# A second pass whose GpSimd only gathers: mix rows fetched a tile ahead, squares built on VectorE, adapter columns rounded later

## The edit

GpSimd no longer waits for the mix's rows and no longer copies them; it gathers them into one of two buffers, a tile ahead. VectorE makes the square in one product with a mask (`of_sample`). On ScalarE and VectorE `a_down(tile + 1)` moves behind `b_down(tile)`, and `act_t(tile + 1, 1)` moves ahead of the sum. The sum's two halves become one instruction over two PSUM banks, which are now allocated in pairs. TensorE runs one chunk of the third batch of `down` ahead of the mix.

```diff
         (GpSimd)
             def load_mix(t):
-                gather(mix_in[:], w_mix, row[:, t, SAMPLES + 1:], mix_ld)
-
-            def set_mix(t):
-                if t >= 1:
-                    pool.wait_ge(mix_done, t)
-                pool.wait_ge(mix_ld, 16 * (t + 1))
-                for s in range(SAMPLES):
-                    rs = slice(ROWS * s, ROWS * (s + 1))
-                    nc.gpsimd.tensor_copy(mix_raw[rs, rs], mix_in[rs, :]).then_inc(mix_set, 1)
-                pool.wait_ge(mix_set, SAMPLES * (t + 1))
+                if t >= 2:
+                    pool.wait_ge(mix_set, t - 1)
+                gather(mix_in[:, t % 2, :], w_mix, row[:, t, SAMPLES + 1:], mix_ld[t % 2])
...
-            load_mix(0)
-            set_mix(0)
+            for t in range(2):
+                load_mix(t)
...
             for t in range(1, TILES):
                 if 2 <= t + 1 < TILES:
                     load_a_down(t + 1)
-                load_mix(t)
-                set_mix(t)
-                if t + 1 < TILES:
                     load_b_down(t + 1)
+                    load_mix(t + 1)
...
         (ScalarE, tile_step)
                 if more:
-                    a_down(tile + 1, first=first)
                     act_t(tile + 1, 0, first=first)
+                    act_t(tile + 1, 1, first=first)
                 if not first:
                     h_part(tile - 1, first=second)
                 if more:
-                    act_t(tile + 1, 1, first=first)
                     act_t(tile + 1, 2, first=first)
                 b_down(tile, first=first)
+                if more:
+                    a_down(tile + 1, first=first)
                 mix(tile, first=first)
...
+            def mix_squares(tile, first=False):
+
+                dve.wait_ge(mix_ld[tile.parity], tile.of_parity(16))
+                if not first:
+                    dve.wait_ge(mix_done, tile.times(1))
+                nc.vector.tensor_tensor(mix_raw[:].rearrange("p (s n) -> p s n", s=SAMPLES),
+                                        mix_in[:, tile.parity, :].unsqueeze(1).to_broadcast([P, SAMPLES, ROWS]),
+                                        of_sample[:], ALU.mult).then_inc(mix_set, 1)
...
             def h_sum(tile):
                 dve.wait_ge(d_mm, tile.times(1, 1))
                 dve.wait_ge(x_ld[tile.parity], tile.of_parity(16))
-                for half in range(2):
-                    rows = xr[tile.parity][:, HH * half:HH * (half + 1)]
-                    last = nc.vector.tensor_tensor(rows, d_out(tile, half), rows, ALU.add)
-                last.then_inc(h_done, 1)
+                rows = xr[tile.parity].rearrange("p (a n) -> p a n", a=2)
+                nc.vector.tensor_tensor(rows, d_both(tile), rows, ALU.add).then_inc(h_done, 1)
...
         (VectorE, tile_step)
                     td_t(tile - 1)
+                mix_squares(tile, first=first)
                 if more:
-                    a_down(tile + 1)
                     act_t(tile + 1, 0)
+                    act_t(tile + 1, 1)
                 if not first:
                     h_sum(tile - 1)
                     h_part(tile - 1)
                 if more:
-                    act_t(tile + 1, 1)
                     act_t(tile + 1, 2)
                 b_down(tile)
+                if more:
+                    a_down(tile + 1)
                 if not first:
                     out_sum(tile - 1)
                 mix(tile)
...
             def tile_step(tile, second=False):        (TensorE)
-                down(tile, 0, first=second and tile.offset == 1 and False)
+                down(tile, 0)
                 adapt_down(tile - 1)
                 down(tile, 1)
+                down(tile, 2, part=slice(0, 1))
                 mix(tile - 1, first=second)
-                down(tile, 2)
+                down(tile, 2, part=slice(1, None))
```

More of the change, by code:

```diff
@@ L102, in build @@
         own = sb("own", [P, SAMPLES, 2, RANK])
+        of_sample = sb("of_sample", [P, SAMPLES, ROWS])
         of_lo = sb("of_lo", [P, 1])
@@ L123, in build @@
         mix_lo = sb("mix_lo", [P, P], F32R)
-        mix_in = sb("mix_in", [P, ROWS])
+        mix_in = sb("mix_in", [P, 2, ROWS])
         def at_part(w, tile, b):
             return w[:, tile.parity, b, 0:4 * P].rearrange("p (c n) -> p c n", n=P)
-        banks = [[ctx.enter_context(nc.psum_tensor(f"ps{s}{n}", [P, 512], F32)) for n in range(4)] for s in range(2)]
+        two_banks = [[ctx.enter_context(nc.psum_tensor(f"ps{s}{i}", [P, 2, 512], F32)) for i in range(2)]
+                     for s in range(2)]
+        banks = [[two_banks[s][n // 2][:, n % 2, :] for n in range(4)] for s in range(2)]
+        d_two = two_banks[1]
         d_banks = (banks[1][0:2], banks[1][2:4])
@@ L145, in build @@
         lo_set = sem("lo_set")
-        mix_zero = sem("mix_zero")
+        of_sample_zero = sem("of_sample_zero")
+        of_sample_set = sem("of_sample_set")
         w_hi_done = sem("w_hi_done")
@@ L172, in build @@
         bd_ld = [sem(f"bd_ld{n}") for n in range(2)]
-        mix_ld = sem("mix_ld")
+        mix_ld = [sem(f"mix_ld{n}") for n in range(2)]
         mix_set = sem("mix_set")
@@ L269, in d_out, with d_both @@
             return d_banks[tile.parity][half][:, SR:SR + HH] if tile.parity == half == 0 else d_banks[tile.parity][half][:, 0:HH]
+        def d_both(tile):
+            at, step = (0, 512) if tile.parity else (SR, 512 - SR)
+            flat = d_two[tile.parity][:].rearrange("p a n -> p (a n)")
+            return flat[:, at:at + 2 * step].rearrange("p (a n) -> p a n", a=2)[:, :, 0:HH]
         def td_out(tile):
@@ L475, in _ @@
                                     pattern=[[-1, P]], channel_multiplier=1).then_inc(consts, 1)
-            nc.gpsimd.memset(mix_raw[:], 0.0).then_inc(mix_zero, 1)
-            pool.wait_ge(mix_zero, 1)
+            pool.wait_ge(consts, 1)
             pool.wait_ge(row_done, 3)
@@ L647, in mix @@
             def mix(tile, first=False):
-                act.wait_ge(mix_set, tile.times(SAMPLES, SAMPLES))
+                act.wait_ge(mix_set, tile.times(1, 1))
                 if not first:
@@ L807, in _ @@
             nc.vector.memset(own[:], 0.0).then_inc(own_zero, 1)
+            nc.vector.memset(of_sample[:], 0.0).then_inc(of_sample_zero, 1)
+            dve.wait_ge(of_sample_zero, 1)
+            for s in range(SAMPLES):
+                nc.vector.memset(of_sample[ROWS * s:ROWS * (s + 1), s, :], 1.0).then_inc(of_sample_set, 1)
+            dve.wait_ge(of_sample_set, SAMPLES)
             dve.wait_ge(own_zero, 1)
@@ L1032, in _, with down @@
             pair_step(Step(0, last_pair))
-            def down(tile, b, first=False):
+            def down(tile, b, part=slice(None), first=False):
                 pe.wait_ge(at_done, tile.times(NS, b + 1))
@@ L1043, in down @@
                         pe.wait_ge(h_done, tile.times(1, -1))
-                for k in batches[b]:
+                for k in batches[b][part]:
                     r = chunk_rows[k]
@@ L1050, in down @@
                                                     start=(k == 0 and t == 0), stop=(k == FC - 1 and t == 2))
-                last.then_inc(dn_mm, 1)
+                if k == batches[b][-1]:
+                    last.then_inc(dn_mm, 1)
             def adapt_down(tile):
```

## The program it belongs to

```python
def lora_add(base, inp, A, B):
    Ab = A[layer_idx][lora_indices]
    Bb = B[layer_idx][lora_indices]
    t = jnp.einsum('bri,bni->bnr', Ab, inp)
    return base + jnp.einsum('bor,bnr->bno', Bb, t) * SCALE
gate = lora_add(jnp.einsum('bnh,fh->bnf', x, W_gate), x, A_gate, B_gate)   # F = 1376, rank 16
up = lora_add(jnp.einsum('bnh,fh->bnf', x, W_up), x, A_up, B_up)
act = jax.nn.silu(gate) * up
x = x + lora_add(jnp.einsum('bnf,hf->bnh', act, W_down), act, A_down, B_down)
W = weights[condition]                      # (128, 32, 32)
x = x + jnp.einsum('bct,bcd->bdt', x, W)
```

## Baseline

| | before |
|---|---|
| median of 3 runs | 1044.34 us (1035.33 to 1046.33) |
| profiled execution, its own time | 1042.55 us |
| span of its profile | 1040.7 us |
| TensorE (PE) busy | 944.3 us, 91% |
| VectorE (DVE) busy | 536.3 us, 52% |
| ScalarE (ACT) busy | 338.6 us, 33% |
| GpSimd (POOL) busy | 475.9 us, 46% |
| idle of PE ahead of the mix's first matmul (L1070), all 32 | 71.8 us |
| granted TensorE clock, mean | 0.96 |
| data moved | 154.13 MB |

### One profiled run, no edit

How to read it: one execution, slowest core, us unless ns; L and a number is a source line. 1 busy time by engine, 2 the same in 40 slices (tenths; PEclk the granted TensorE clock), 3 DMA queues, 4 the chain that set the end, 5 groups by cost and what they waited for, 6 DMA issues and landing times.

```text
span 1040.7 us, 15212 instructions
## 1 busy us (share of the span) xinstructions
PE 944.3 (91%) x5052; PEld 844.7 (81%) x5052; DVE 536.3 (52%) x946; ACT 338.6 (33%) x581; POOL 475.9 (46%) x552
## 2 busy tenths in 40 slices
PE   8699899999999999999999988787877888798786
PEld 7588788888888888888888878787877888788786
DVE  4674654555455455645545445444444444444454
ACT  4533332333233233323323223233232223332331
POOL 4423533542453354245335244654555555555551
PEclk9699999999999999999999999899999998899899
DMA  7565555455545544554554464555555555555541
GB/s 242 189 199 160 159 181 151 123 147 141 160 130 171 148 129 144 142 162 134 165 147 134 136 173 121 141 155 124 145 144 143 145 145 145 143 145 140 136 132 53
DMA packets 111417, 154.13 MB, mean 148 GB/s; under 512 B 28480, under 2 KB 82368, under 8 KB 111392
## 3 DMA queue, kind: packets, MB, share of 16 engines
q1 hardware_dynamic: 87840, 79.88, 26.9%
q0 software_dynamic: 23552, 73.95, 25.9%
HBM read 122.32 MB, written 31.46 MB: 148 GB/s over the span
## 4 chain that ended last, share of the span: by engine, by line
PE 82%; issue 8%; DMA 3%; DVE 2%; POOL 2%; ACT 1%; SPq 0%; DVEq 0%; ACTq 0%; POOLq 0%
PE ps L1048 28%; PE ps L969 14%; PE ps L968 14%; PE ps L967 14%; PE ps L988 3%; PE ps L989 3%; POOL raw L424 2%; PE ps L1070 2%; DMA raw<-in_b_all,row 2%; PE ps L1072 1%; PE ps L1071 1%; PE ps L1058 1%; PE ps L1059 1%; DMA raw<-in_w_down 1%; DVE b_gu L727 1%
## 5 line engine op out<-in xcount | busy, mean ns | idle before, releaser
L967 PE MATMUL ps<-wgu_hi,xt_hi 128*128 128x512 f32 (+2 forms) x768 | 293.9, 383 | 9.3 <-DVE wgu_lo L700 6.0
L969 PE MATMUL ps<-wgu_hi,xt_lo 128*128 128x512 f32 (+2 forms) x768 | 293.8, 382 | 0.0
L968 PE MATMUL ps<-wgu_lo,xt_hi 128*128 128x512 f32 (+2 forms) x768 | 293.6, 382 | 0.0
L424 POOL DMA_INDIRECT raw<-in_b_all,row x96 | 104.7, 1091 | 277.9 <-DVE b_gu L727 260.3
L967 PEld LDWEIGHTS ps<-wgu_hi,xt_hi 128*128 128x128 f32 x768 | 145.7, 190 | 35.7 <-DVE wgu_lo L700 4.6
L727 DVE SCALAR_TENSOR_TENSOR b_gu<-raw,of_lo,b_gu 128x1024 fp32r<-128x1024 f32 (+2 forms) x96 | 111.0, 1172 | 121.1 <-ACT b_gu L508 121.1
L508 ACT ACTIVATE b_gu<-raw 128x1024 fp32r<-128x1024 f32 (+2 forms) x128 | 111.2, 881 | 190.1 <-DMA raw<-in_b_all,row 133.0
L424 POOL DMA_INDIRECT raw<-in_agu_all,row x128 | 137.7, 1076 | 65.1 <-issue 48.7
L968 PEld LDWEIGHTS ps<-wgu_lo,xt_hi 128*128 128x128 f32 x768 | 145.6, 190 | 25.3
L969 PEld LDWEIGHTS ps<-wgu_hi,xt_lo 128*128 128x128 f32 x768 | 145.6, 190 | 24.4
L1048 PE MATMUL ps<-wd_hi,wgu_hi 128*128 128x320 f32 (+2 forms) x704 | 158.8, 308 | 3.3 <-DVE wgu_lo L700 3.3
(11 more groups left out here) (55 smaller groups left out, 939.4 us busy)
## 6 DMA issues: line engine op xcount, KB each, us to landing
turned<-blocks SPq DMA_DIRECT2D x64, 256.0 KB, 3.3
raw<-turned SPq DMA_DIRECT2D x64, 176.0 KB, 4.0
act_sb<-turned SPq DMA_DIRECT2D x64, 176.0 KB, 4.1
raw<-in_x_cols SPq DMA_DIRECT2D x16, 512.0 KB, 3.9
raw<-in_x_rows SPq DMA_DIRECT2D x32, 256.0 KB, 2.8
out<-raw SPq DMA_DIRECT2D x32, 256.0 KB, 2.3
turned<-blocks SPq DMA_DIRECT2D x32, 192.0 KB, 6.0
raw<-in_w_down SPq DMA_DIRECT2D x10, 256.0 KB, 4.8
```

The lines of the kernel that those rows point to most:

```text
L424: return nc.gpsimd.indirect_dma_start(to, None, rows, bass.IndirectOffsetOnAxis(at, 0)).then_inc(sem, 16)
L967: nc.tensor.matmul(ps, x_hi, w_hi, start=(c == 0), stop=False)
L968: nc.tensor.matmul(ps, x_hi, w_lo, start=False, stop=False)
L969: last = nc.tensor.matmul(ps, x_lo, w_hi, start=False, stop=(with_a and c == HC - 1))
```

## Measured

Run time went down by 9.1%.

The kernel after the change takes 947.48 us (median of 3 runs, 946.47 to 948.80) against 1044.34 us before, a ratio of 0.909 (95% interval 0.901 to 0.918).

The account below looks back on a forecast made before the run. The prediction took the second pass to be bound by GpSimd and what hangs behind it. Going from 13.3 to 10.1 us over 32 tiles takes 102 us off 1044, for 943 us, range 927 to 975 us.

Parts of the forecast that it names:

- GpSimd sets the period: Second pass: GpSimd's busy 7.2 us a tile, 3.8 us waiting for the mix's rows and gaps make about 13.3 us.
- Six gathers are left on GpSimd, an estimated 8.5 us a tile: Second pass: with the landing wait and four copies off GpSimd, its six gathers take an estimated 8.5 us a tile.
- What is left is TensorE, 9.9 us a tile plus a little: Second pass: 66 matmuls take 8.6 us and seven others 1.3 us; 10.1 us a tile was used for the saving.
- The clock comes back to full once TensorE doesn't idle: Second pass: granted clock 0.94 returns to full; if it stayed and only idle time went, about 72 us saved.
- Transfers packed tighter do not hold it back: Second pass: the transfers' share rises from 0.55 to about 0.73; late landing would put the saving between 72 and 102 us.
- The adapter rounding ahead of the sum as a cause of the wait: Second pass: rounding of late adapter rows ahead of the sum makes TensorE wait before the mix, 61.0 us in 23 tiles.
- the forecast's strongest objection: Second pass: adapter rounding, now last, delays the next tile's first matmuls, 1 us a tile beyond the saving: 1075 us; slower, 0.02.

## Afterwards

### Why the prediction was right

The main cause: in the second pass GpSimd gathers rows for every tile, and the kernel before also made it wait for the mix's rows to land and then copy four blocks, while the gathers behind these in its queue stood still. Six gathers with their gaps took 7.8 us a tile, the wait 3.8 us, the copies with the gap behind them 1.7 us. Such a cycle, some 13.2 us a tile, was longer than TensorE's work, 9.9 us a tile, so the adapter rows came late and TensorE idled. With GpSimd's part of the change alone, and the old order everywhere else, the kernel took 947.6 us, as with the whole change (947.5 us).

- **GpSimd sets the period.** The forecast said so from its waits (99.2 us in 26 tiles) and busy time. Right, and shown three ways: GpSimd's part alone gives the whole gain; the rest of the change without it gives 22 of 94 us (1019.7 us); adding nothing but the wait for the landing to the new kernel costs 35 us (982.3 us). The 37 us from there to 1019.7 us are the copies on GpSimd (44.3 us in that kernel's trace, partly made up for by a landing that was sooner than with the wait alone) together with the lost lead, as the mix's rows were no longer gathered a tile ahead; the two weren't separated.
- **Six gathers are left on GpSimd, an estimated 8.5 us a tile.** Right in that they fit under TensorE's 9.9 us, and a little too high: they took 7.8 us, and GpSimd waited the other 2.1 us for a free buffer.
- **What is left is TensorE, 9.9 us a tile plus a little.** Right: 740 matmuls in 100 us, no idle time, 9.9 us. The forecast took 10.1 us off 13.3 us for 32 tiles, 102 us; the chains show 13.2 and 9.9 us over 30.6 tiles, 99.8 us.
- **The clock comes back to full once TensorE doesn't idle.** Right: the granted clock rose from 0.94 to 1.00. Of the 99.8 us, 69.6 us are idle time that went, and 30.2 us are busy time that the same matmuls no longer took. A matmul right behind idle time takes longer on the chain even at full clock (0.47 us for the mix's first one in the kernel before, 0.23 us after); with 28 such waits that is an estimated 7 us of the 30.2 us, and the rest is the clock, an estimated 23 us. No run had the idle time without the lower clock, so the clock's share is read from the trace alone.
- **Transfers packed tighter do not hold it back.** Right: their share rose from 0.55 to 0.73, as forecast, and no load is on the chain of a steady tile.
- **The adapter rounding ahead of the sum as a cause of the wait.** This was the step that missed. The forecast gave the new order a part in the gain. With GpSimd's part of the change alone the old order is just as fast (947.6 us, the mix starting right behind the 24 matmuls). TensorE's wait ahead of the mix was there because the rows were late, not because their rounding was early. The order was worth something (22 us) only while GpSimd still set the period. There GpSimd waited 95.3 us for the mix's rows in place of 120.2 us, and from its first to its last gather of them it took 17.7 us less; so the greater part of the 22 us is GpSimd's own shorter cycle and not the sum starting earlier.
- **The start of the second pass was left out.** There the new order does what the forecast's strongest objection named: the late rounding holds back the next tile's first matmuls, but once, not in every tile. TensorE waits 6.5 us in place of 3.3, and its next 24 matmuls take 5.7 us in place of 4.9, 4.1 us in all. With the old order in that tile alone the wait was 4.5 us and the time 945.7 us. In the profiled execution the first pass ran 2.4 us longer as well; its last matmul started at 610.6 us in the kernel before and between 611.6 and 613.1 us in the others, one execution of each, and the reason is open. These two, 6.5 us in that execution, are of the size of the 4.5 us by which the time came out above the likeliest value, 943 us; the kernel before itself ran from 1035 to 1046 us, so the remainder can't be told from noise.

### What to carry to other kernels

When an engine that issues transfers for others also waits for one of them, add up its whole cycle (instructions, gaps, landing, what it does with the data) and compare it with the bound engine's; an engine 46% busy was the bottleneck here, and looked like a late load two engines further on. Take the wait out of that queue before reordering the consumers: the consumers' order was worth 22 us with the wait and the copies in place and nothing that the times show without them. After moving work later in a steady loop, look at the first pass through it, where the buffers it now stands behind may come from somewhere slower.

The Trainium skill, "DMA: Bandwidth & Descriptors", Rules for kernel authors, says to issue a transfer early, compute, and wait on its semaphore late; the trace agrees: what the early wait cost here came from its place in the queue that issues the other transfers (35 us for that wait alone).

### What the runs showed that was not expected

The gather of the mix's rows (16 KB) occupies GpSimd for a median of 0.94 to 0.95 us in every kernel, but its landing, from issue, had a median of 3.0 us after the change, 3.8 us with the order's part alone, 4.6 us with the wait put back and 4.7 us before; single ones ran from 2.5 to 6.3 us. It was not shortest where the transfers were lightest: the median was 3.0 us at a share of 0.73. When it is issued against the bulk reads of the activations differs between these kernels; that this is the reason is a guess from the timelines and was not isolated. The Trainium skill, "Perfetto Trace Analysis", DMA Instruction — SWDGE (GPSIMD), says that the profiler's end of such an instruction is the end of descriptor generation and not of the data movement; the trace agrees, 0.94 us against 3.0 to 4.7 us, so the wait has to be read from the view of waits and not from the instruction. The Trainium skill, "DMA: Bandwidth & Descriptors", Anatomy of one DMA — SWDGE (gpsimd) path, gives about 2.0 us plus bytes over 436e3 for such a transfer, an estimate of 2.04 us for 16 KB; the shortest landing here was 2.5 us and the medians were well above it, and the measurement decides.
